# A two-layer decoder on one core: layer 1 reordered, attention values scaled on GpSimd, first head and position table fetched inside layer 0

### Which function is being tuned?

```python
# layer 1, 16 heads of 64, both lanes
q, k, v = norm(x) @ Wq, norm(x) @ Wkv           # 1024 rows each
sim = q @ k.T
pos = min(reversed_cumsum(sigmoid(sim)), 63)    # contextual positions (CoPE)
sim += interpolate(q @ pos_emb, pos)            # between floor(pos) and ceil(pos)
x += (softmax(sim) @ v) @ Wout + b_out          # attention
x += cross_attention(norm(x), ctx, mask) + out_b   # 64 context rows
x += (silu(norm(x) @ w1[e]) * (norm(x) @ w3[e])) @ w2[e]   # one expert per 128 rows
```

### What does the change do?

Four things change. (1) The product of a unit's values with the inverse totals, one VectorE operation that reads PSUM, becomes a ScalarE copy out of PSUM and a GpSimd multiply in SBUF. (2) The position table is loaded and split in layer 0, and the loads of head 0 are issued in layer 0 as soon as lane 0's parts are stored. The weights w_b and w_c of layer 0 now share their memory with q, k and v of the first slots. (3) Layer 1's startup takes the rows and w_out first, transposes and projects tile 0 first, and makes value_w within tile 0, copied out by ScalarE in place of VectorE. (4) In each tile of layer 1 the transposes and projections of the next tile are interleaved with the scores and probabilities; the next tile's normalisation comes ahead of the cross attention's sum; the last product (narrow) of a tile runs in the next one. x_att and x have two buffers.

```diff
 # layer 0
+            for half in range(2):
+                sp.dma_start(pos_rows[half * DH:(half + 1) * DH], a["L1_attn_pos_emb"]).then_inc(pos_loaded, 16)
...
-            sp.wait_ge(parts_stored, PARTS_OF_TILE * TILES)
+            sp.wait_ge(parts_stored[0], PARTS_OF_TILE * TILES)
+            load_head(sp, scratch, ahead, 0, 0)
+            sp.wait_ge(parts_stored[1], PARTS_OF_TILE * TILES)
+            sp.wait_ge(pos_loaded, 32)
             end_of_pass(sp, "sync", 0, meet)
...
                 if now: update_state(c)
+                if step == 0: split_positions()
 # attention
-            for slot in range(SLOTS):
-                load(slot, slot)
+            for slot in range(1, SLOTS):
+                load_head(sp, scratch, heads, slot, slot)
...
         def _(pool):
+            def finish(n):
+                pool.wait_ge(sig["inverted"], n + 1)
+                pool.wait_ge(sig["folded_out"], n + 1)
+                nc.gpsimd.tensor_tensor(out[:, n % 2], out[:, n % 2], spread(inv[:, :, None], P, UT, DH),
+                                        ALU.mult).then_inc(sig["out"], 1)
...
+                if m >= 2:
+                    finish(m - 2)
                 if m:
                     pool.wait_ge(sig["logits"], UT * m)
                 nc.gpsimd.memset(cope[:, :, WB:S], 0.0).then_inc(sig["filled"], 1)
...
         def _(pe):
-            pe.wait_ge(pos_split, 1)
...
+            def folded_out(n):
+                act.wait_ge(sig["folded"], n + 1)
+                if n >= 2:
+                    act.wait_ge(stored(n), n // 2 * 16)
+                nc.scalar.copy(out[:, n % 2].rearrange("p t d -> p (t d)"), bank[:, 6, 0:UT * DH]).then_inc(
+                    sig["folded_out"], 1)
...
                 exponential(n, 1)
+                if n:
+                    folded_out(n - 1)
                 if more:
                     lay(m, 2)
...
         def _(dve):
-            dve.wait_ge(pos_loaded, 32)
...
-            def finish(n, inverted):
-                link.until(inverted)
-                dve.wait_ge(sig["folded"], n + 1)
-                if n >= 2:
-                    dve.wait_ge(stored(n), n // 2 * 16)
-                nc.vector.tensor_tensor(out[:, n % 2], bank[:, 6, 0:UT * DH].rearrange("p (t d) -> p t d", t=UT),
-                                        spread(inv[:, :, None], P, UT, DH), ALU.mult).then_inc(sig["out"], 1)
...
                 logits_of(n, 1)
-                if n:
-                    finish(n - 1, inverted)
 # layer 1, loads
-            sp.dma_start(wq_t[:], a["L1_w_q_t"].rearrange("(k p) n -> p k n", p=P)).then_inc(wq_loaded, 16)
-            sp.dma_start(wo[:], a["L1_out_w_t"].rearrange("(k p) n -> p k n", p=P)).then_inc(wo_loaded, 16)
             load_rows(0)
             sp.dma_start(w_out[:], a["L1_attn_Wout"].rearrange("(k p) n -> p k n", p=P)).then_inc(w_out_loaded, 16)
+            sp.dma_start(wq_t[:], a["L1_w_q_t"].rearrange("(k p) n -> p k n", p=P)).then_inc(wq_loaded, 16)
...
+            sp.dma_start(wo[:], a["L1_out_w_t"].rearrange("(k p) n -> p k n", p=P)).then_inc(wo_loaded, 16)
 # layer 1, TensorE
-            make_score_w(0)
-            make_score_w(1)
-            make_value_w(0)
-            make_value_w(1)
-            turn_attended(0)
+            turn_attended(0, 0)
+            turn_attended(0, 1)
             pe.wait_ge(w_out_loaded, 16)
             project_attended(0, 0)
             project_attended(0, 1)
+            make_score_w(0, 0)
+            make_score_w(1, 0)
+            make_score_w(0, 1)
             turn_att(0)
+            make_score_w(1, 1)
             for c in range(TILES):
                 more = c + 1 < TILES
                 scores(c, 0)
+                if more:
+                    turn_attended(c + 1, 0)
                 scores(c, 1)
                 if more:
-                    turn_attended(c + 1)
+                    turn_attended(c + 1, 1)
+                if c == 0:
+                    make_value_w(0, 0)
+                    make_value_w(0, 1)
+                    make_value_w(1, 0)
+                    make_value_w(1, 1)
+                if more:
                     project_attended(c + 1, 0)
                 turn_probs(c, 0)
+                if more:
+                    project_attended(c + 1, 1)
                 turn_probs(c, 1)
                 apply_values(c, 0)
                 apply_values(c, 1)
                 if more:
-                    project_attended(c + 1, 1)
+                    turn_att(c + 1)
+                if c:
+                    narrow_lane(c - 1, 0)
                 turn_ffn(c, 0)
                 turn_ffn(c, 1)
+                if c:
+                    narrow_lane(c - 1, 1)
                 gate(c)
                 up(c)
-                if more:
-                    turn_att(c + 1)
-                narrow(c)
 # layer 1, VectorE
                 add_mask(c, 1)
+                divide(c, 0)
                 shift(c, 1)
-                divide(c, 0)
-                divide(c, 1)
                 output_bias(c)
                 if more:
                     input_bias(c + 1)
-                if c:
-                    dve.wait_ge(stored, 16 * c)
-                add_cross(c, 0)
-                add_cross(c, 1)
-                ffn_normalize(c, 0)
-                ffn_normalize(c, 1)
+                divide(c, 1)
                 if more:
                     add_attended(c + 1)
                     att_moments(c + 1)
+                    att_normalize(c + 1)
+                if c >= 2:
+                    dve.wait_ge(stored, 16 * (c - 1))
+                add_cross(c, 0)
+                ffn_normalize(c, 0)
+                add_cross(c, 1)
+                ffn_normalize(c, 1)
+                if c:
+                    add_ffn(c - 1)
                 open_gate(c)
-                if more:
-                    att_normalize(c + 1)
                 fill_hidden(c)
-                add_ffn(c)
+            add_ffn(TILES - 1)
```

More of the change, by code:

```diff
@@ L210, in e4m3_vector, with layer0_inputs @@
     return nc.vector.tensor_tensor(out, v, step, ALU.add)
-def layer0_inputs(nc, ctx):
+def layer0_inputs(nc, ctx, ahead):
     def sb(name, shape):
@@ L430, with build_layer0 @@
 TURN_CROSS, TURN_SELF, TURN_NEXT = range(3)
-def build_layer0(nc, a, keep, scratch, held, held_loaded):
+def build_layer0(nc, a, keep, scratch, held, held_loaded, ahead):
     with ExitStack() as ctx:
@@ L442, in build_layer0 @@
         x_stored = ctx.enter_context(nc.semaphore("l0_x_stored"))
-        parts_stored = ctx.enter_context(nc.semaphore("l0_parts_stored"))
+        parts_stored = [ctx.enter_context(nc.semaphore(f"l0_parts_stored{lane}")) for lane in range(B)]
+        pos_loaded = ctx.enter_context(nc.semaphore("l0_pos_loaded"))
         bank = psum_banks(ctx, nc, "l0")
@@ L1324, in third_part, with split_positions @@
                                         ALU.subtract).then_inc(sig["part3"], 1)
+            def split_positions():
+                ahead_pos = ahead["pos"]
+                dve.wait_ge(pos_loaded, 32)
+                link.tick(nc.vector.tensor_tensor(pos_diff[:, 0:KNOTS - 1], pos_rows[:, 1:KNOTS], pos_rows[:, 0:KNOTS - 1],
+                                                  ALU.subtract))
+                link.tick(nc.vector.tensor_tensor(pos_diff[:, KNOTS - 1:KNOTS], pos_rows[:, 0:1],
+                                                  pos_rows[:, KNOTS - 1:KNOTS], ALU.subtract))
+                link.sync()
+                link(nc.vector.tensor_copy(ahead_pos[:, 0, :], pos_diff[:]))
+                link(nc.vector.tensor_tensor(pos_rest[:], pos_diff[:], ahead_pos[:, 0, :], ALU.subtract))
+                link(nc.vector.tensor_copy(ahead_pos[:, 1, :], pos_rest[:]))
+                link.tick(nc.vector.tensor_tensor(ahead_pos[0:DH, 2, :], pos_rest[0:DH], ahead_pos[0:DH, 1, :], ALU.subtract))
+                link.tick(nc.vector.tensor_copy(ahead_pos[DH:P, 2, :], pos_diff[DH:P]))
+                for half in range(2):
+                    rows = slice(half * DH, (half + 1) * DH)
+                    link.tick(nc.vector.tensor_copy(ahead["fold"][rows, :], ident[rows, rows]))
+                link.sync()
             link(nc.vector.memset(xs[:], 0.0))
@@ L1413, with build_attention @@
 OFFSET_WORD = OFFSET_BITS >> 16
-def build_attention(nc, a, keep, scratch):
+def build_attention(nc, a, keep, scratch, ahead):
     with ExitStack() as ctx:
@@ L1630, in scores @@
                     query_part, key_part = PRODUCTS[step]
-                    last = nc.tensor.matmul(out, q[:, slot, tile, query_part, :], keys(key_part),
+                    last = nc.tensor.matmul(out, q[slot][:, tile, query_part, :], keys(key_part),
                                             start=(step == 0), stop=(step == len(PRODUCTS) - 1))
@@ L1703, in attend @@
                     tiles = slice(half * TILES // 2, (half + 1) * TILES // 2)
-                    scores(bank[:, 2 + half, :], slot, u * UT + t, lambda part: k[:, slot, tiles, part, :],
```

(133 more changed lines are left out.)

186 lines of the change are left out of this document (81 added, 105 removed).

### What does the profiler show before the change?

How to read it: one execution, slowest core, us unless ns; L and a number is a source line. 1 busy time by engine, 2 the same in 40 slices (tenths; PEclk the granted TensorE clock), 3 DMA queues, 4 the chain that set the end, 5 groups by cost and what they waited for, 6 DMA issues and landing times. The chain is left out here.

```text
span 2767.3 us, 44986 instructions
## 1 busy us (share of the span) xinstructions
PE 2338.0 (84%) x17138; PEld 1607.7 (58%) x17138; DVE 2204.2 (80%) x3627; ACT 1840.1 (66%) x3152; POOL 338.6 (12%) x334
## 2 busy tenths in 40 slices
PE   5899999994588788778888888888878867899998
PEld 4677777762355455445555555555545535667675
DVE  4666666664899999999999999999999994454453
ACT  1455555541798899779999999999979955111121
POOL 0000000001111111111111111111111101000000
PEclk9999999997899999899999999999999989899998
DMA  4022222223412112112121121212112002332320
GB/s 148 9 65 66 69 69 69 69 66 91 69 29 53 30 33 49 30 29 53 31 51 33 34 48 31 54 30 53 31 29 54 8 5 71 110 101 62 89 55 8
DMA packets 282741, 144.25 MB, mean 52 GB/s; under 512 B 189569, under 2 KB 274690, under 8 KB 282114
## 3 DMA queue, kind: packets, MB, share of 16 engines
q1 hardware_dynamic: 282370, 139.76, 21.4%
HBM read 93.59 MB, written 46.14 MB: 50 GB/s over the span
## 5 line engine op out<-in xcount | busy, mean ns | idle before, releaser
L1631 PE MATMUL banks_at<-at_k,at_q 128*128 128x512 bf16 (+2 forms) x3072 | 553.0, 314 | 220.8 <-DVE at_minus_top L2159 179.5
L1631 PEld LDWEIGHTS banks_at<-at_k,at_q 128*128 128x128 bf16 x3072 | 245.2, 101 | 433.4 <-DVE at_minus_top L2159 213.0
L1873 ACT COPY at_routed<-at_routed 128x1024 f32<-128x1024 f32 x320 | 333.8, 1043 | 53.4 <-DVE at_routed L1986 48.7
L1986 DVE COPY_PREDICATED at_routed<-at_lifted,at_routed 128x1024 f32<-128x1024 int16 x256 | 334.0, 1305 | 1.7 <-ACT at_routed L1873 1.7
L2159 DVE CUSTOM_DVE_ANT_0 at_logits<-banks_at,at_cope 128x1024 f32<-128x1024 f32 x256 | 308.1, 1204 | 9.9 <-PE banks_at L1631 9.3
L1712 PE MATMUL banks_at<-at_slants,keep_ident 128*128 128x256 f32 x512 | 278.1, 633 | 44.0 <-DVE at_slants L2014 44.0
L1878 ACT ACTIVATE at_logits<-at_logits,at_minus_top 128x1024 f32<-128x1024 f32 x256 | 294.1, 1149 | 7.2 <-DVE at_minus_top L2159 2.0
L1736 PEld LDWEIGHTS banks_at<-at_probs_t,at_v 128*64 128x64 f32 x4096 | 218.4, 136 | 113.5 <-issue 110.1
L1723 PE MATMUL banks_at<-keep_ident,at_logits 128*128 128x128 f32 x2048 | 277.3, 279 | 6.5 <-ACT at_probs_t L1885 0.5
L1619 POOL MEMSET at_cope<- 128x3072 f32 x64 | 170.6, 2666 | 827.7 <-DVE at_minus_top L2159 827.7
L1736 PE MATMUL banks_at<-at_probs_t,at_v 128*64 128x128 f32 x4096 | 267.3, 278 | 0.1
(11 more groups left out here) (323 smaller groups left out, 4106.4 us busy)
## 6 DMA issues: line engine op xcount, KB each, us to landing
scratch_q<-l_q SPq DMA_DIRECT2D x16, 768.0 KB, 5.5
scratch_k<-l_k SPq DMA_DIRECT2D x16, 768.0 KB, 5.3
at_k<-scratch_k SPq DMA_DIRECT2D x32, 384.0 KB, 5.2
l_w<-in_L_ffn_w SPq DMA_DIRECT2D x16, 704.0 KB, 6.1
scratch_v<-l_probs_t SPq DMA_DIRECT2D x16, 512.0 KB, 5.7
at_q<-scratch_q SPq DMA_DIRECT2D x64, 128.0 KB, 3.2
at_q<-scratch_q SPq DMA_DIRECT2D x32, 256.0 KB, 4.2
at_k<-scratch_k SPq DMA_DIRECT2D x32, 256.0 KB, 5.9
```

Source lines behind the costliest of these rows:

```text
L1631: last = nc.tensor.matmul(out, q[:, slot, tile, query_part, :], keys(key_part), start=(step == 0), stop=(step == len(PRODUCTS) - 1))
L1873: nc.scalar.copy(out, lower).then_inc(sig["laid"], 1)
L1986: nc.vector.copy_predicated(out, mask_of(m, level), upper).then_inc(sig["picked"], 1)
```

### How long did it take before?

| what | before |
|---|---|
| time, median of three | 2770.99 us |
| profiled execution: its own time, its span | 2769.01 us, 2767.3 us |
| 700 to 2240 us (attention), 1540 us | VectorE busy 1519.72, ScalarE 1393.50, TensorE 1288.01, GpSimd 274.18 |
| 2400 to 2700 us (layer 1), each 100 us | TensorE busy 93.30, 93.29, 92.77; VectorE 48.05, 49.77, 50.37 |
| layer 1, start to start of the scores of two neighbouring tiles | 2524.82 to 2572.65 us |
| TensorE's idle stretches in that tile | 0.64, 0.62, 1.58, 0.52 us |
| first scores of layer 1 | 2378.03 us |
| the last tile of layer 1, TensorE idle ahead of the turned probabilities | 6.72 and 0.70 us |
| one VectorE pass over 128x1024 in the softmax of layer 1 | 1.21 to 1.23 us |
| ScalarE copy of 128x256 f32 out of PSUM (in layer 1, two of them) | 0.65 us |
| granted clock of TensorE, mean | 0.957 |

### What happened to the run time?

The kernel now needs 1.5% less time.

The changed kernel takes 2730.94 us, the median of four runs (2721.96 to 2733.12), against 2770.78 us before. The ratio is 0.9854, 95% interval 0.983 to 0.9878. The profiled execution is the fastest of the four, 2721.96 us with a span of 2720.2 us, so a sum over stages of the two traces (47 us) is larger than the difference of the medians (40 us). Executions of one kernel scatter: 15 of the kernel before lay between 2761.94 and 2775.27 us.

The account below looks back on a forecast made before the run. The prediction took VectorE to bound the attention, GpSimd's tables its start and TensorE layer 1. Its terms, 20 + 4 + 17 = 41 us, gave 2730 us, between 2712 and 2750.

Parts of the forecast that it names:

- The attention, 20 us: Attention: VectorE is the bound and loses a 0.41 us multiply in each of 64 units, at most 26 us; 20 taken.
- The 6 us between 26 and 20: Attention: allowance for a ScalarE copy that in some units will not fit and for GpSimd's multiply holding up VectorE.
- The feared contention: Attention: GpSimd's multiply may hold up VectorE, as its tables did when two 64x64 copies took 3.13 us.
- The start of the attention, 4 us: First scan, at 698.55 us, no longer waits for loads and split, only for GpSimd's tables ending at 693.17; 5 us, 4 taken.
- the up to 2 us set aside for it: Layer 0: the table's split, moved there, costs up to 2 of the 5 us gained at the attention's start.
- Layer 1, 17 us: Layer 1: TensorE is the bound; shorter waits in seven tiles give 13 us, and with last tile and startup the stage gives 17.
- the gain of a tile: Layer 1: of 3.36 us TensorE idles in a 47.8 us tile, 1.5 us stay; seven tiles give 13 us.
- 1.5 us were to remain: Layer 1 tile: VectorE finishes lane 1 about 18.7 us after the scores begin, TensorE arrives after 17.2, so 1.5 us of waiting stay.
- 2 for the startup: Layer 1 startup: waits for the rows in place of the first weights and fills waits behind the first projection; 2 us gained.
- 1.9 for tile 0: Layer 1, tile 0: its share as one of the seven tiles that together give 13 us.
- 2 for the last tile: Layer 1, last tile: keeps its wait of some 7 us, but the moved product fills 2 us of later ones.
- The other side: Attention: GpSimd's multiply blocks VectorE 1.1 us in each of 64 units, adding 70 us, 2794 us in all; slower given 0.04.

### Why was the prediction right in its sum and where its terms missed?

The prediction was 2730 us, a gain of 41 us as 20 in the attention, 4 at its start and 17 in layer 1. The kernel took 2730.94 us against 2770.78. The main cause of the 39.8 us is layer 1: with the old layer 1 put back alone the kernel took 2753.93 us, 23.0 more. In the new order TensorE works through part of its waits, and its clock stays up. The second cause is the operation that VectorE shed in each unit of the attention: with it put back alone the kernel took 2748.65 us, 17.7 more. Each of these differences carries an uncertainty of some 7 us. That the sum met the measured time within 1 us is partly luck: the attention and its start came out some 4 us short and layer 1 some 6 us over, and executions scatter by more than that. Within layer 1 the prediction counted idle time of TensorE that stayed, and did not count the clock, which gave more than that.

**The attention, 20 us: right in size, half right in reason.** The prediction said that VectorE, busy 1519.72 of 1540 us, bounds this stage and that its 0.41 us operation in 64 units is worth 26 us at most. The bound holds: the common unit fell from 23.95 to 23.67 us, and the stage by 18.1 us in the traces, with VectorE busy 1520.30 of the same 1540 us. The 6 us between 26 and 20 were put down to a copy of ScalarE that might not fit and to GpSimd holding VectorE up. Neither shows. ScalarE's copy took 0.36 us and the large copy behind it still ended 0.46 us before VectorE needed it (0.59 before the change); only in two of 55 common units was it under 0.05 us. VectorE was 0.30 us earlier than before the change both ahead of GpSimd's multiply and behind it. The difference is in how the operation was priced: the 0.41 us of its record overlap its successor, which starts 0.33 us after it, so its removal was worth 0.33 us at once and 0.28 over the whole unit.

The feared contention does appear elsewhere in the kernel before: the casts of 128x64 took 2.03 and 2.20 us while GpSimd made its tables, and take 0.20 us now that they run in layer 0, away from the tables. The Trainium skill, "SBUF — State Buffer", section "SBUF: two separate sides", describes a port pair that VectorE in its fast modes and GpSimd hold exclusively, for a whole instruction. The casts agree; GpSimd's multiply of 0.63 us fell on a VectorE operation that takes one of its two inputs from PSUM, and delayed nothing.

**The start of the attention, 4 us: 2.4 measured.** The prediction took the end of GpSimd's tables, which the first scan must wait for, as fixed at 693.17 us. It moved to 696.07, as SyncE has to issue the first head's seven loads, from 673.07 to 681.08 us, before it reaches the barrier behind which those tables start. With these loads back in the attention and only the split kept early, the stretch from layer 0's last store to the first scan was 56.2 us, against 55.9 with them and 58.5 before (one execution each). The split gives the gain and the early fetch gives 0.3 us. Whether the split cost layer 0 the up to 2 us set aside for it stays open: the last store of x came at 640.25 us against 640.10 before in the two traces, but over all traces it lies between 638.96 and 641.72 us with the old layer 0 and between 640.25 and 645.27 with the new one.

**Layer 1, 17 us: the right bound, but the gain of a tile priced wrongly; 23.0 us by the run with the old layer 1, 26.5 by the traces.** Some 3 of the 26.5 us belong to the execution and not to the change: with the same old code tile 0 took 50.97 us in the trace of the kernel before and 47.81 in that of the run with the old layer 1 put back. TensorE bounds the stage, and the waits ahead of the turned probabilities shrink as said: 1.5 us were to remain, 1.61 do. The term that missed is the gain of a tile. It was put at 1.9 us, from idle time alone, with the matrix products at their old cost. A tile of the old order takes 47.83 us and one of the new 43.8 to 44.9, some 3.2 less. The idle part was put too high: over tiles 1 to 6 TensorE's idle time falls by 7.1 us, 1.2 in a tile, because a new wait for the next tile's rows takes up to 0.85 us. What was left out is larger: the busy time falls by 12.4 us, with the same products. In the old order TensorE's granted clock falls to a mean of 0.69 in the 3.5 us that hold the second set of transposes, and to 0.92 in the 7.5 us behind them; in the new order it stays at 1.00. Filler products that nobody reads, put into the two waits of the old order, kept it at 1.00 too: the tile went from 47.83 to 46.34 us and the kernel to 0.9967 of its time before (0.995 to 0.9984). That shows the clock as a cause by itself, worth 1.5 us of the 3.2 in a tile. With the 1.2 us of idle time that leaves some 0.6 us of busy time in a tile that these runs do not separate. With too many fillers (4.35 us of them in 2.2 us of waits) the tile stayed at 47.72.

The startup and tile 0 together gained 9.4 us and the last tile lost 2.4, in sum 7.0, close to the 5.9 that the prediction's terms make for them (2 for the startup, 1.9 for tile 0, 2 for the last tile). This too is partly luck, as the parts differ. The startup alone gained 17.2 us: the value weights, 7.1 us of TensorE, moved out of it into tile 0, waits of 4.34, 3.36 and 0.68 us went, and the products for the score weights took 7.2 in place of 9.8 us. Tile 0 gave 7.8 back. It holds the value weights now, while its last product, 5.9 us, moved on into tile 1. The last tile in turn holds two such products; it is only 2.4 us longer, as later waits went, while those ahead of its turned probabilities grew from 7.4 to 8.6 us. The rest of tile 0's loss is a new wait that the prediction did not see. The rows of tile 1 are now wanted between the scores of tile 0's two lanes, while their loads stand behind the experts'. TensorE waited 7.35 us, and the scores behind the wait took 5.46 in place of 3.60 us. With these loads issued ahead of the experts', tile 0 took 49.98 in place of 58.79 us.

**The other side, slower at 2794 us because GpSimd's multiply blocks VectorE, did not happen**: the multiply cost VectorE no measurable time.

### What carries over to other kernels?

Price a removed wait of TensorE by the products behind it as well as by its length: look for a group that takes longer behind a wait than it does elsewhere, and at the granted clock of that stretch. Price a removed operation by the distance between the starts of its neighbours, not by its record. And when work is moved ahead of a barrier or a consumer is moved earlier, follow the queue that issues the transfers: the engine that issues them may be the one the barrier waits for, and an earlier consumer needs its load to be earlier in the queue too.

### What did the runs show of the hardware?

- In the old order TensorE waited 0.62 and 1.58 us, with 1.1 us of transposes between the waits, and its granted clock fell to 0.50, the lower of its two levels, 1.2 and 2.4 GHz: eight transposes took 1.97 us behind the second wait, and 1.09 with the clock at 1.00. In the new order a single wait of 1.61 us left it at 1.00. The two waits do not settle it alone: in the first tile of layer 1, in the run with the old layer 1 put back, the clock stayed at 1.00 behind them and the transposes took 1.09 us. What else decides is not shown. The Trainium skill, "TensorE: Matmul & The Clock Gate", section "What's actually happening", has a gate with these two levels that follows how busy the engine has been; the trace agrees on the levels, with a granted clock of 0.50 and of 1.00.
- Casts of 128x64 on VectorE took 2.03 and 2.20 us beside GpSimd's tables and 0.20 us without, and a pair of 64x64 copies 3.13 and 0.41 us. The operations with two inputs between those casts kept their 0.22 us.
- SyncE took 1.94 us to issue three loads of k's pieces and 5.37 for the three of q's behind the stores, so seven early loads are 8 us of an engine that others wait for.
